# Layer norm of a projection stage spread between its splits, inputs loaded two batches ahead, and the attention stage's first loads and tables moved

## The chip, the cores and the metric

One core of a Trainium2 chip runs the whole program. The metric is the device time of one execution in microseconds (us); lower is better. The core has TensorE (PE, matrix products), VectorE (DVE), ScalarE (ACT), GpSimd (POOL) and SyncE (SP, which here issues nearly all DMAs). The engines run their own instruction streams and meet at semaphores.

## The reference

Sixteen sequences x of 1024 rows by 256 columns go through one transformer layer whose norms are modulated per sequence:

```python
mod = (silu(c) @ wmod).reshape(16, 6, 1, 256)
sa, ca, ga, sb, cb, gb = (mod[:, i] for i in range(6))   # ga, gb kept away from 0
h = layernorm(x) * (1 + ca) + sa
x = x + ga * attention(h)        # 16 heads of 16, relative positions in keys and values
h = layernorm(x) * (1 + cb) + sb
x = x + gb * mixture_of_depths_ffn(h)
```

The first norm and the products `Q = h Wq`, `K = h Wk`, `V = h Wv` are the work of the projection stage. The attention adds to each score the product of the query with a relative key, clipped at a distance of 32.

## The kernel before, in words

The program has three stages, one after the other, with a block of constants ahead of each: `setup_project` and `project`, `setup_attend` and `attend`, `setup_ffn` and `ffn`. A block ends only when all its engines have ended, so nothing of the next one is issued before.

**Projection** (`project`, line 237). One step per sequence (batch), in a loop that holds two, the last two written out. `xin` holds two batches. In a step PE fills PSUM banks in the order f = 0 to 13 (`fill`, line 518): eight fills of Q and K (two products of 512 columns per fill, in float32), two of the position constants (`wcT`, 16 rows), four of V. There are seven banks, `bank(f) = ps[f % 7]`, so fill f waits until fill f - 7 has been read (`bank_free`, line 549). Each Q, K or c fill is split into three bfloat16 parts:

- ACT: part 1 is the bank rounded (`split`, lines 466 and 468).
- DVE: `rest` is the bank minus part 1 (lines 388 and 391), in one of four `rest` buffers.
- ACT: part 2 is `rest` rounded (`split_again`, line 474). ACT takes split(f) and then split_again(f - 1).
- POOL: part 3 is `rest` minus part 2 (line 432), which gives the `rest` buffer back (`rest_free`).

V goes from its banks to `vout` by a DVE copy (line 402); the copies wait until POOL has done all ten part 3 (line 394), and with two `vout` buffers the third copy waits for the store of the first. SP stores the parts (lines 320 and 323) and V (line 328), in that order, and so V's stores are its last work in a step. At the head of a step SP first waits for `x_free` and `m_free`, loads x and the modulation of the next batch (lines 297 and 298), and then gives `parts_free`, without which ACT doesn't begin split(0) of the step (line 478).

The norm of the next batch is one block on DVE, `norm` (line 350), taken at f = `NORM_AT` = 3: eight `bn_stats` (line 355), eight `bn_aggr` (358), variance plus epsilon (360), a wait for POOL's inverse root (`root`, line 424), `nmr` (363), eight scalings `nrm` (369), and then `normed`. POOL takes `root` as the first thing in its step. PE turns `nrm` in four groups of four transposes (`turn`, line 510) behind the fills f in `TURN_AT` = 7, 9, 11, 13, through one bank `tp`; ACT writes each turned group to `hT` (line 454), behind the same f, or behind the last split_again where f is above 9. PE waits for all four at the end of the step (line 570).

**Constants of the attention** (`setup_attend`, line 656). SP loads three tables and waits for DVE; DVE makes the three parts of the relative keys (lines 700 to 710), subtracts the far relative value from `rvt` (line 712) and copies the identity (714); SP packs the parts into `rkp` by six DMAs (line 680) and waits for them. POOL writes the rows of ones of `kpk` (line 686).

**Start of the attention** (`attend`). SP loads q of four head groups (seven DMAs each, line 768 and 769), k of three (six each, line 774), and two of v (line 779), q0, q1 and k0 first. PE then makes 24 tables of query times relative key for the groups 0 and 1 (`table`, line 859), each of eight products of 64 columns into one bank, `SPARE`, which ACT copies to `dt` (`table_out`, line 1040) before PE may go on. Behind them stand 64 tiles of row scores of group 0 (line 903) with their maxima on DVE (line 1118), and only then the first regular step. POOL turns the loaded v into `vs` (line 1177).

Of the kernel before, what the change touches and what calls it, by code (L numbers as in the profile page):

```python
# [30 lines left out]
P = 128  # L31
# [205 lines left out]
def project(nc, io, dr, w, nbatch=B):  # L237

    with ExitStack() as ctx:
# [53 lines left out]
        NORM_AT = 3  # L293
        TURN_AT = (7, 9, 11, 13)
# [5 lines left out]
        @blk.sync  # L300
        def _(sp):
            load(sp, 0, 0)

            def step(b, p, last):
                if not last:
                    sp.wait_ge(x_free, 1)
                    sp.wait_ge(m_free, 1)
                    load(sp, b + 1, 1 - p)
                    sp.sem_inc(x_free, -1)
                    sp.sem_inc(m_free, -1)  # L310
                sp.wait_ge(parts_out[p], 16 * STORES)
# [22 lines left out]
            sp.sem_inc(x_free, 1)  # L334
            sp.sem_inc(m_free, 1)
            if nbatch > 2:
                with sp.Fori(0, nbatch - 2, 2) as b:
                    for p in range(2):
                        step(b + p, p, False)
            step(nbatch - 2, 0, False)  # L340
            step(nbatch - 1, 1, True)
            for p in range(2):
                sp.wait_ge(parts_out[p], 16 * STORES)

        @blk.vector
        def _(v):
# [3 lines left out]
            def norm(p, first):  # L350

                v.wait_ge(x_in[p], 16)
                v.sem_inc(x_in[p], -16)
                for t in range(NB):
                    v.bn_stats(stats[:, t], xin[:, p, t]).then_inc(dve_step, 1)
# [4 lines left out]
                v.tensor_scalar(veps[:], mv[:, :, 1], EPS, None, ALU.add).then_inc(var_ok, 1)  # L360
                v.wait_ge(rstd_ok, 1)
                v.sem_inc(rstd_ok, -1)
                v.scalar_tensor_tensor(nmr[:], mv[:, :, 0], -1.0, rstd[:], ALU.mult, ALU.mult).then_inc(dve_step, 1)
                v.wait_ge(dve_step, 2 * NB + 1)
                if not first:
                    v.wait_ge(nrm_free, 1)
                    v.sem_inc(nrm_free, -1)
                for t in range(NB):
                    v.tensor_scalar(nrm[:, t], xin[:, p, t], rstd[:, t:t + 1], nmr[:, t:t + 1],
                                    ALU.mult, ALU.add).then_inc(dve_step, 1)  # L370
                v.wait_ge(dve_step, 3 * NB + 1)
                v.sem_inc(normed, 1)
                v.sem_inc(x_free, 1)
                v.sem_inc(dve_step, -(3 * NB + 1))

            norm(0, True)
# [42 lines left out]
        def _(pool):  # L419
# [89 lines left out]
        def _(pe):  # L509
# [29 lines left out]
            for n in range(2 * KT):  # L539
                if n == 0:  # L540
# [4 lines left out]
            pe.sem_inc(normed, -1)  # L545
# [15 lines left out]
            def step(p, last):  # L561
                for f in range(FILLS):
                    bank_free(f)
                    fill(f, p)
                    if f in TURN_AT and not last:
                        if f == TURN_AT[0]:
                            pe.wait_ge(normed, 1)
                        turn(TURN_AT.index(f))
                if not last:
                    pe.wait_ge(tp_free, 2 * KT)  # L570
                    pe.sem_inc(tp_free, -2 * KT)
                    pe.sem_inc(normed, -1)
# [82 lines left out]

def setup_attend(nc, io, dr, w):

    with ExitStack() as ctx:
# [12 lines left out]
        def _(sp):  # L671
# [5 lines left out]
                         bass.AP(ext.tensor, 0, [[DK, P], [1, XW * DK]])).then_inc(loaded, 16)  # L677
            sp.wait_ge(split, 1)
# [10 lines left out]
        def _(v):  # L689
# [27 lines left out]
def attend(nc, dr, w, ngroups=B * NG):  # L717


    with ExitStack() as ctx:  # L720
# [23 lines left out]
        S_BANKS, ST_BANKS, RELV_BANK, SPARE = (2, 3), (6, 4, 5), 4, 7  # L744

        q_in, k_in = [sem(f"q_in{i}") for i in range(Q_BUFS)], [sem(f"k_in{i}") for i in range(K_BUFS)]
# [14 lines left out]
        bufs_free, ones_ok = sem("bufs_free"), sem("ones_ok3")  # L761
# [3 lines left out]
        def load_q(sp, g, b4):  # L765

            for n, part in enumerate(Q_PARTS):
                sp.dma_start(qpk[n * DK:(n + 1) * DK, b4], dr["q"][part, bass.ds(g * DK, DK)]).then_inc(q_in[b4], 16)
            sp.dma_start(qpk[ROWS:C_ROWS, b4], dr["c"][:, bass.ds(g * HB, HB)].rearrange("r h t -> r (h t)")).then_inc(q_in[b4], 16)

        def load_k(sp, g, b3):

            for n, part in enumerate(K_PARTS):
                sp.dma_start(kpk[n * DK:(n + 1) * DK, b3], dr["k"][part, bass.ds(g * DK, DK)]).then_inc(k_in[b3], 16)
# [28 lines left out]
        def _(sp):  # L803
            for g in range(UNIT):
                load_q(sp, g, g)
            load_k(sp, 0, 0)
            for g in range(UNIT, Q_BUFS):
                load_q(sp, g, g)
            for g in range(1, K_BUFS):
                load_k(sp, g, g)  # L810
# [26 lines left out]
            def step(g, i, first, left):  # L837
# [5 lines left out]
                if left >= 2:  # L843
                    sp.wait_ge(bufs_free, 1)
                    sp.sem_inc(bufs_free, -1)
                    if left >= 4:
                        load_q(sp, g + 4, i % Q_BUFS)
                    load_v(sp, g + 2)
                    if left >= 3:
                        load_k(sp, g + 3, i % K_BUFS)  # L850
# [7 lines left out]
        def _(pe):  # L858
            def table(f, b4):
# [113 lines left out]
            for f in range(DF):  # L973
                table(f, 0)
# [9 lines left out]
            pe.wait_ge(ones_ok, 2)  # L984
            pe.sem_inc(relv_free, 2)
# [53 lines left out]
        def _(act):  # L1039
            def table_out(f, b4):  # L1040
# [5 lines left out]
                src = bank(SPARE).rearrange("p (x h i) -> p h i x", h=UNIT * HB, i=NB)  # L1046
# [10 lines left out]
            for f in range(DF):  # L1057
                table_out(f, 0)
# [111 lines left out]
        def _(pool):  # L1170
# [14 lines left out]
            for b2 in range(2):  # L1185
                both_values(b2)

# [546 lines left out]
def build(nc, io, out, nbatch=B):  # L1734

    dr = scratch(nc)
    with ExitStack() as ctx:
# [9 lines left out]
        with ExitStack() as c2:  # L1747
            def sb(name, shape, dt=F32):
# [3 lines left out]
                     rvt=sb("rvt", [P, XW, DK]), rvb=sb("rvb", [P, 2, DK]))  # L1752
# [33 lines left out]
```

## Time and profile before

| | before |
|---|---|
| median of 3 runs | 6568.28 us |
| lowest, highest | 6564.5, 6569.17 us |
| the profiled execution | 6581.05 us |
| its span, first to last instruction | 6579.3 us |
| mean granted clock of PE in it | 0.949 |

The profile is of one execution, 12.8 us above the median of the three others; its span leaves out 1.75 us. On a line of the timeline the numbers are the start and the duration in us, the bracket tells how long the engine had stood idle and what released it. "PE", "DVE", "ACT", "POOL" are executed work; "SPq" is the issue of a DMA by SP.

### The profile page before, as it was taken

The numbers are of one execution on the slowest core, as the hardware profiler recorded it, in microseconds if no ns is written. First come the engines' busy times: TensorE is split into PE (matmuls) and PEld (weight loads), VectorE is DVE, ScalarE is ACT, GpSimd is POOL, SyncE is SP. The second block draws the span as 40 slices with busy tenths as digits, with TensorE's granted clock in tenths as the row PEclk, the third lists the DMA queues.
The fourth block names the chain that finished last, engine by engine and source line by source line (L and its number), as shares of the span: only waits on it lengthen the run. The fifth ranks groups of instructions, "written<-read, shape, count | busy, mean of one in ns | idle before, by whom it ended". The sixth has DMA issues, their size and how long they took to land. (4 is left out here: it accounts for less than half of the span.)

```text
span 6579.3 us, 164066 instructions
## 1 busy us (share of the span) xinstructions
PE 5981.0 (91%) x67980; PEld 3204.0 (49%) x67980; DVE 4328.4 (66%) x9393; ACT 3313.1 (50%) x5811; POOL 1251.9 (19%) x1295
## 2 busy tenths in 40 slices
PE   5777599999999999999999999999999999679887
PEld 2344255555455454454555554555555455345554
DVE  4555466666666676666766666666676666378885
ACT  2344165565555555555565555555555555422222
POOL 2333111111111111111111111111111111124343
PEclk7889599999999999999999999999999999889998
DMA  3344322222222222222222122222222221124443
GB/s 100 135 148 143 65 33 36 35 35 39 43 35 38 35 36 35 35 37 44 40 35 36 35 35 35 35 46 36 38 37 35 35 38 29 46 101 128 141 128 102
DMA packets 283094, 377.79 MB, mean 57 GB/s; under 512 B 131103, under 2 KB 218369, under 8 KB 269573
## 3 DMA queue, kind: packets, MB, share of 16 engines
q1 hardware_dynamic: 270084, 342.40, 24.1%
q0 software_dynamic: 12288, 25.21, 1.6%
q8 instruction: 521, 8.54, 0.6%
q14 instruction: 201, 1.64, 0.1%
HBM read 244.04 MB, written 129.62 MB: 57 GB/s over the span
## 5 line engine op out<-in xcount | busy, mean ns | idle before, releaser
L1118 DVE TENSOR_REDUCE tmax<-pp 128x1 f32<-128x512 f32 x4096 | 2770.7, 685 | 718.8 <-PE pp L903 657.6
L1083 ACT ACTIVATE prob<-pp 128x512 f32<-128x512 f32 x4096 | 2382.2, 598 | 1222.9 <-DVE pp L1155 774.7
L917 PE MATMUL pp<-qpk,kpk 98*128 98x512 bf16 (+5 forms) x6656 | 1653.7, 311 | 39.4 <-PEq L992 16.5
L903 PE MATMUL pp<-kpk,qpk 96*128 96x512 bf16 (+7 forms) x5632 | 1609.9, 330 | 43.1 <-DVE tmax L1118 20.9
L1155 DVE TENSOR_TENSOR pp<-pp,dt 128x160 f32<-128x160 f32 (+2 forms) x2560 | 797.3, 312 | 711.1 <-PE pp L917 695.7
L1195 POOL COPY dt<-prob 128x768 f32<-128x768 f32 (+2 forms) x640 | 433.1, 677 | 4190.6 <-PE pp L928 4190.6
L928 PE MATMUL pp<-prob,vs 128*17 128x512 f32 (+3 forms) x11264 | 1086.0, 486 | 7.6 <-PEq L1013 6.1
L917 PEld LDWEIGHTS pp<-qpk,kpk 98*128 98x128 bf16 (+1 forms) x6656 | 558.9, 100 | 830.5 <-ACT prob L1083 518.9
L903 PE MATMUL pp<-identb,dt 128*32 128x32 bf16 (+1 forms) x5632 | 806.4, 203 | 0.0
L903 PEld LDWEIGHTS pp<-kpk,qpk 96*128 96x128 bf16 (+1 forms) x5632 | 531.4, 100 | 495.1 <-DVE tmax L1118 324.4
L903 PEld LDWEIGHTS pp<-identb,dt 128*32 128x32 bf16 (+1 forms) x5632 | 447.9, 96 | 657.3 <-issue 545.1
L943 PE MATMUL pp<-dt,rvt 128*16 128x32 f32 x16384 | 526.7, 244 | 51.8 <-issue 51.6
L943 PEld LDWEIGHTS pp<-dt,rvt 128*16 128x16 f32 x16384 | 493.8, 107 | 114.3 <-issue 114.0
L876 PE MATMUL pp<-qpk,rkp 96*128 96x64 bf16 x6144 | 478.1, 234 | 56.1 <-PEq L866 40.7
L946 PE MATMUL pp<-dt,rvt 128*16 128x28 f32 x4096 | 513.0, 244 | 15.7 <-issue 15.5
L948 PE MATMUL pp<-dt,rvt 128*16 128x28 f32 x4096 | 509.3, 242 | 4.5 <-issue 4.4
L1048 ACT ACTIVATE dt<-pp 128x512 f32<-128x512 f32 (+1 forms) x768 | 443.2, 577 | 103.9 <-PE pp L876 95.2
L876 PEld LDWEIGHTS pp<-qpk,rkp 96*128 96x128 bf16 x6144 | 367.9, 111 | 129.9 <-issue 41.0
L1101 ACT ACTIVATE ctxs<-pp 128x512 f32<-128x512 f32 x128 | 77.8, 608 | 685.8 <-PE pp L948 685.8
L948 PEld LDWEIGHTS pp<-dt,rvt 128*16 128x16 f32 x4096 | 370.7, 118 | 11.6 <-issue 11.3
L946 PEld LDWEIGHTS pp<-dt,rvt 128*16 128x16 f32 x4096 | 354.8, 115 | 13.8 <-issue 13.7
L928 PEld LDWEIGHTS pp<-prob,vs 128*17 128x17 f32 x11264 | 266.4, 116 | 172.4 <-issue 150.7
(143 smaller groups left out, 4794.2 us busy)
## 6 DMA issues: line engine op xcount, KB each, us to landing
qpk<-q_parts SPq DMA_DIRECT2D x384, 128.0 KB
kpk<-k_parts SPq DMA_DIRECT2D x384, 128.0 KB, 7.3
xin<-in_L_attn_x_dram SPq DMA_DIRECT2D x32, 1024.0 KB, 5.8
rb<-recip_by_head SPq DMA_DIRECT2D x256, 128.0 KB, 2.7
q_parts<-part SPq DMA_DIRECT2D x96, 256.0 KB, 2.2
k_parts<-part SPq DMA_DIRECT2D x96, 256.0 KB, 2.3
v_by_block<-vout SPq DMA_DIRECT2D x128, 128.0 KB, 1.7
rb<-v_by_block SPq DMA_DIRECT2D x64, 256.0 KB, 7.2
```

The costliest lines, as they stand in the source:

```text
L876: mm = pe.matmul(out[:, k], w["rkp"][0:ROWS, at:at + P], q[:, a], start=True, stop=True)
L903: mm = pe.matmul(o, l, r, start=(n == 0), stop=(n == len(mms) - 1), skip_group_check=True)
L917: mm = pe.matmul(to, kpk[0:rows, b3, at:at + P], queries(qpk[0:rows, b4], h, lo, hi), start=(n == 0), stop=True, skip_group_check=True)
L928: mm = pe.matmul(ctxT[32 * h:32 * h + DK + 1, lo:hi], vs[:, b2, jb, :, far * HB + h], prob[:, q % RING * HB + h, lo - c * CH:hi - c * CH], ...
L943: pe.matmul(out[32 * q:32 * q + DK], w["rvt"][:, XW - 1 - x], win[:, :, :, x], start=True, stop=(0 < q < 3), skip_group_check=True)
L946: pe.matmul(out[0:DK, :, 1:NB], w["rvt"][:, XW - 1 - x], win[:, :, 0:NB - 1, x], start=False, stop=True, skip_group_check=True)
L948: mm = pe.matmul(out[96:96 + DK, :, 0:NB - 1], w["rvt"][:, XW - 1 - a], win[:, :, 1:NB, a], start=False, stop=True, skip_group_check=True)
L1048: act.activation(to[:, :, j0:j1, x0:x0 + XF], src[:, :, i0:i0 + j1 - j0, :], ACT.Copy).then_inc(dt_ok, 1)
L1083: act.activation(prob[:, q % RING * HB + t % HB], bank(ST_BANKS[t % 3]), ACT.Exp, scale=SCALE).then_inc(exp_ok, 1)
L1118: v.tensor_reduce(tmax[:, t // NC, t % NC:t % NC + 1], bank(S_BANKS[t % 2]), AX, ALU.max).then_inc(s_free, 1)
L1155: v.tensor_tensor(cols, cols, dt[:, i % Q_BUFS, h, jb, x0:x0 + hi - lo], ALU.add).then_inc(added, 1)
L1195: pool.tensor_copy(dt[:, b4, :, jb, x0:x0 + hi - lo], prob[:, s0:s0 + HB, lo - c * CH:hi - c * CH]).then_inc(pool_step, 1)
```

## The change

In the projection, the norm is cut up over the splits f = 0 to 9 of the step before: two `bn_stats` at each of f = 0 to 3, aggregation at 4, `nmr` and the first two scalings at 6, two scalings at each of 7 to 9. `normed` is given twice, once per half. POOL takes its root at f = 2. The turns stand behind the fills 9, 10, 11 and 12. SP loads x and modulation of batch b + 2 at the head of step b, and those of batches 0 and 1 ahead of all. In the attention, the loads of q0, q1 and k0 are issued in the block of constants, behind the three constant loads and ahead of the wait for DVE; the two subtractions on `rvt` go from DVE in that block to POOL behind its first two v groups; the first 24 tables go through the banks 4 to 7 in turn.

```diff
-        NORM_AT = 3
-        TURN_AT = (7, 9, 11, 13)
+        STATS_AT, SPREAD_AT, ROOT_AT, POOL_ROOT_AT = 0, 4, 6, 2
+        TURN_AT = (9, 10, 11, 12)
...
-            load(sp, 0, 0)
-
-            def step(b, p, last):
-                if not last:
+            for b in range(2):
+                load(sp, b, b)
+
+            def step(b, p, more):
+                if more:
                     sp.wait_ge(x_free, 1)
                     sp.wait_ge(m_free, 1)
-                    load(sp, b + 1, 1 - p)
+                    load(sp, b + 2, p)
...
+            def norm_beside(f, p):
+                if STATS_AT <= f < SPREAD_AT:
+                    for t in (2 * f, 2 * f + 1):
+                        stats_of(t, p)
+                if f == SPREAD_AT:
+                    spread_of_rows()
+                if f == ROOT_AT:
+                    root_taken(False)
+                if ROOT_AT <= f < ROOT_AT + NB // 2:
+                    for t in (2 * (f - ROOT_AT), 2 * (f - ROOT_AT) + 1):
+                        scaled(t, p)
 
             def step(p, last):
                 for f in range(QK + NC):
                     rows = P if f < QK else H
-                    if f == NORM_AT and not last:
-                        norm(1 - p, False)
+                    if not last:
+                        norm_beside(f, 1 - p)
                     v.wait_ge(part1_ok, f + 1)
...
             def step(p, last):
-                if not last:
-                    root()
                 for f in range(QK + NC):
                     rows = P if f < QK else H
+                    if f == POOL_ROOT_AT and not last:
+                        root()
                     pool.wait_ge(part2_ok, f + 1)
...
                     if f in TURN_AT and not last:
-                        if f == TURN_AT[0]:
-                            pe.wait_ge(normed, 1)
-                        turn(TURN_AT.index(f))
+                        n = TURN_AT.index(f)
+                        pe.wait_ge(normed, 1 + n // KT)
+                        turn(n)
...
+            for g in range(UNIT):
+                load_q(sp, dr, w, g, g)
+            load_k(sp, dr, w, 0, 0)
             sp.wait_ge(split, 1)
...
-            for r, (lo, hi) in enumerate(((0, XA), (XA, XW))):
-                done(v.tensor_tensor(w["rvt"][:, lo:hi], w["rvt"][:, lo:hi],
-                                     rvb[:, r].unsqueeze(1).broadcast_to([P, hi - lo, DK]), ALU.subtract))
+            v.wait_ge(split, 1)
...
+        EARLY_BANKS = (4, 5, 6, 7)
...
-            def table(f, b4):
+            def table(f, b4, banks=(SPARE,)):
...
-                else:
-                    pe.wait_ge(dt_ok, f)
-                out = bank(SPARE).rearrange("p (x n) -> p x n", x=XF)
+                if f >= len(banks):
+                    pe.wait_ge(dt_ok, f - len(banks) + 1)
+                out = bank(banks[f % len(banks)]).rearrange("p (x n) -> p x n", x=XF)
...
             for b2 in range(2):
                 both_values(b2)
+            for r, (lo, hi) in enumerate(((0, XA), (XA, XW))):
+                pool.tensor_tensor(w["rvt"][:, lo:hi], w["rvt"][:, lo:hi],
+                                   w["rvb"][:, r].unsqueeze(1).broadcast_to([P, hi - lo, DK]), ALU.subtract
+                                   ).then_inc(rvt_ok, 1)
```

## Rows read from the trace of the kernel before

**Rows 1.** The first line of the profile's page.
```profile
span 6579.3 us, 164066 instructions
```
**Rows 2.** Busy times by stretch: projection; row scores of group 0. Last: clock, DMA share, GB/s.
```profile
60.00:674.00 614.00, 470.95 (x1408) 242.75 (x1408) 324.91 (x639) 241.55 (x384) 222.21 (x176) 0.88 0.39 137
...
740.00:797.00 57.00, 46.03 (x178) 14.79 (x176) 43.06 (x67) 0.00 (x0) 2.62 (x3) 0.50 0.02 6
```
**Rows 3.** Timeline, PE's first fills of the steps 0, 6, 14 and 15.
```profile
77.12 9.65 PE L523 MATMUL ps<-hT,wqT 128*128 128x512 f32 x16 [1.99 <-PEq L553]
...
303.51 8.80 PE L523 MATMUL ps<-hT,wqT 128*128 128x512 f32 x16 [1.97 <-PEq L553]
...
605.60 7.11 PE L523 MATMUL ps<-hT,wqT 128*128 128x512 f32 x16 [1.80 <-PEq L553]
...
642.87 7.11 PE L523 MATMUL ps<-hT,wqT 128*128 128x512 f32 x16 [1.57 <-PEq L553]
```
**Rows 4.** Timeline of step 14, all engines, in part.
```profile
598.97 1.27 POOL L432 TENSOR_TENSOR part<-rest,part 16x512 bf16<-16x512 f32 x1 [0.26 <-POOL part L432]
...
606.01 1.07 DVE L402 COPY vout<-ps 128x512 f32<-128x512 f32 x1 [0.38 <-DVEq L399]
...
608.58 0.40 SPq L297 DMA_DIRECT2D xin<-in_L_attn_x_dram  x1
...
609.97 1.33 ACT L468 ACTIVATE part<-ps 128x512 bf16<-128x512 f32 x2 [5.36 <-ACTq L479]
...
614.24 2.71 DVE L355 BATCH_NORM_STATS2 stats<-xin 128x6 f32<-128x256 f32 x8 [0.59 <-DVEq L353]
...
618.02 1.64 POOL L424 TENSOR_TENSOR rstd<-veps,mhalf 128x8 f32<-128x8 f32 x1 [17.78 <-POOLq L423]
...
619.81 1.09 DVE L363 SCALAR_TENSOR_TENSOR nmr<-mv,rstd 128x8 f32<-128x8 f32 x1 [1.97 <-DVEq L362]
...
621.08 4.67 DVE L369 TENSOR_SCALAR nrm<-xin,rstd,nmr 128x256 f32<-128x256 f32 x8 [0.18 <-DVEq L367]
621.14 1.26 POOL L432 TENSOR_TENSOR part<-rest,part 128x512 bf16<-128x512 f32 x1 [0.26 <-POOL part L432]
...
629.29 1.15 POOL L432 TENSOR_TENSOR part<-rest,part 128x512 bf16<-128x512 f32 x1 [0.26 <-POOL part L432]
```
**Rows 5.** Busy times by stretch in step 14: PE, PEld, DVE, ACT, POOL, then clock.
```profile
619.60:625.80 6.20, 0.00 (x0) 0.00 (x0) 5.76 (x9) 0.00 (x0) 3.88 (x4) 0.93 0.33 127
625.80:630.00 4.20, 4.13 (x8) 1.30 (x9) 2.77 (x4) 3.10 (x6) 1.99 (x2) 0.50 0.00 0
```
**Rows 6.** Timeline of step 15, which has no norm: one subtraction, and V's fills.
```profile
646.49 0.69 DVE L391 TENSOR_TENSOR rest<-ps,part 128x512 f32<-128x512 f32 x1 [2.07 <-ACT part L468]
...
660.31 7.17 PE L535 MATMUL ps<-wvT,hT 128*128 128x256 f32 x32
```
**Rows 7.** Timeline of the constants and the start of the attention, in part.
```profile
682.03 0.43 DVE L700 MEMSET tab<- 16x446 f32 x1 [10.96 <-DMA rvt<-relv_ext]
...
692.61 2.65 SPq L768 DMA_DIRECT2D qpk<-q_parts  x6
...
708.14 0.62 PE L876 MATMUL pp<-qpk,rkp 96*128 96x64 bf16 x8 [40.66 <-PEq L866]
708.80 0.54 ACT L1048 ACTIVATE dt<-pp 128x448 f32<-128x448 f32 x1 [46.02 <-PE pp L876]
...
738.18 2.26 POOL L1177 TENSOR_TENSOR vs<-rb,rvb 128x512 f32<-128x512 f32 x2 [53.74 <-POOLq L1174]
...
739.46 0.59 PE L903 MATMUL pp<-kpk,qpk 96*128 96x128 bf16 x2 [0.88 <-PEq L883]
```
**Rows 8.** Busy times by stretch while the first groups are loaded; last DMA share and GB/s.
```profile
700.00:708.00 8.00, 0.00 (x0) 0.00 (x0) 0.00 (x0) 0.00 (x0) 0.00 (x0) 0.50 1.06 140
708.00:714.00 6.00, 3.10 (x40) 2.32 (x40) 0.00 (x0) 2.35 (x5) 0.00 (x0) 0.50 1.01 134
```
**Rows 9.** Landing times of the DMAs into `rb`, 700 to 900 us; the first v load is the longest.
```profile
DMA to landing us min/median/max: 2.6/2.8/24.9
```
**Rows 10.** The same for the six DMAs into `rkp`.
```profile
DMA to landing us min/median/max: 1.8/1.8/1.8
```

More of the change, by code:

```diff
@@ L333, in _ @@
                 sp.sem_inc(parts_out[p], 16 * STORES)
[L334 to L337, printed above, removed]
+            if nbatch > 4:
+                with sp.Fori(0, nbatch - 4, 2) as b:
                     for p in range(2):
-                        step(b + p, p, False)
-            step(nbatch - 2, 0, False)
-            step(nbatch - 1, 1, True)
+                        step(b + p, p, True)
+            for b in range(nbatch - 4, nbatch):
+                step(b, b % 2, b + 2 < nbatch)
             for p in range(2):
@@ L348, in _, with stats_of, spread_of_rows @@
                 v.sem_inc(v_out[r], 32)
[L350 to L355, printed above, removed]
+            def stats_of(t, p):
+                if t == 0:
+                    v.wait_ge(x_in[p], 16)
+                    v.sem_inc(x_in[p], -16)
+                v.bn_stats(stats[:, t], xin[:, p, t]).then_inc(dve_step, 1)
+            def spread_of_rows():
                 v.wait_ge(dve_step, NB)
@@ L360, in norm, with root_taken @@
                 v.tensor_scalar(veps[:], mv[:, :, 1], EPS, None, ALU.add).then_inc(var_ok, 1)
+            def root_taken(first):
                 v.wait_ge(rstd_ok, 1)
@@ L367, in norm, with scaled @@
                     v.sem_inc(nrm_free, -1)
[L368 to L376, printed above, removed]
+                v.wait_ge(dve_step, 2 * NB + 1)
+            def scaled(t, p):
+                v.tensor_scalar(nrm[:, t], xin[:, p, t], rstd[:, t:t + 1], nmr[:, t:t + 1],
+                                ALU.mult, ALU.add).then_inc(dve_step, 1)
+                if t % (NB // 2) == NB // 2 - 1:
+                    v.wait_ge(dve_step, 2 * NB + 1 + t + 1)
+                    v.sem_inc(normed, 1)
+                if t == NB - 1:
+                    v.sem_inc(x_free, 1)
+                    v.sem_inc(dve_step, -(3 * NB + 1))
+            for t in range(NB):
+                stats_of(t, 0)
+            spread_of_rows()
+            root_taken(True)
+            for t in range(NB):
+                scaled(t, 0)
+            def norm_beside(f, p):
[3 more added lines that the diff above has]
+                if f == SPREAD_AT:
+                    spread_of_rows()
+                if f == ROOT_AT:
[3 more added lines that the diff above has]
+                        scaled(t, p)
             def step(p, last):
@@ L539, in _ @@
             for n in range(2 * KT):
-                if n == 0:
-                    pe.wait_ge(normed, 1)
+                pe.wait_ge(normed, 1 + n // KT)
                 turn(n)
@@ L544, in _ @@
             pe.sem_inc(tp_free, -2 * KT)
-            pe.sem_inc(normed, -1)
+            pe.sem_inc(normed, -2)
             pe.sem_inc(nrm_free, 1)
@@ L571, in step @@
                     pe.sem_inc(tp_free, -2 * KT)
-                    pe.sem_inc(normed, -1)
+                    pe.sem_inc(normed, -2)
                     pe.sem_inc(nrm_free, 1)
@@ L653, with load_q, load_k @@
 Q_BUFS, K_BUFS = 4, 3
+def load_q(sp, dr, w, g, b4):
+    for n, part in enumerate(Q_PARTS):
+        sp.dma_start(w["qpk"][n * DK:(n + 1) * DK, b4], dr["q"][part, bass.ds(g * DK, DK)]).then_inc(w["q_in"][b4], 16)
+    sp.dma_start(w["qpk"][ROWS:C_ROWS, b4], dr["c"][:, bass.ds(g * HB, HB)].rearrange("r h t -> r (h t)")).then_inc(w["q_in"][b4], 16)
+def load_k(sp, dr, w, g, b3):
+    for n, part in enumerate(K_PARTS):
+        sp.dma_start(w["kpk"][n * DK:(n + 1) * DK, b3], dr["k"][part, bass.ds(g * DK, DK)]).then_inc(w["k_in"][b3], 16)
 def setup_attend(nc, io, dr, w):
@@ L744, in attend @@
         S_BANKS, ST_BANKS, RELV_BANK, SPARE = (2, 3), (6, 4, 5), 4, 7
-        q_in, k_in = [sem(f"q_in{i}") for i in range(Q_BUFS)], [sem(f"k_in{i}") for i in range(K_BUFS)]
+        EARLY_BANKS = (4, 5, 6, 7)
+        q_in, k_in = w["q_in"], w["k_in"]
         v_in, vraw_free = sem("v_in"), sem("vraw_free")
@@ L760, in attend @@
         d_full, dt_ok, pool_base = sem("d_full"), sem("dt_ok"), sem("pool_base")
-        bufs_free, ones_ok = sem("bufs_free"), sem("ones_ok3")
+        bufs_free, ones_ok, rvt_ok = sem("bufs_free"), sem("ones_ok3"), sem("rvt_ok")
         dve_step, pool_step, act_step = sem("dve_step3"), sem("pool_step3"), sem("act_step3")
         blk = ctx.enter_context(nc.Block())
[L765 to L774, printed above, removed]
         def load_v(sp, g):
@@ L803, in _ @@
         def _(sp):
-            for g in range(UNIT):
-                load_q(sp, g, g)
-            load_k(sp, 0, 0)
             for g in range(UNIT, Q_BUFS):
-                load_q(sp, g, g)
+                load_q(sp, dr, w, g, g)
             for g in range(1, K_BUFS):
-                load_k(sp, g, g)
+                load_k(sp, dr, w, g, g)
             sp.sem_inc(vraw_free, 1)
@@ L846, in step @@
                     if left >= 4:
-                        load_q(sp, g + 4, i % Q_BUFS)
+                        load_q(sp, dr, w, g + 4, i % Q_BUFS)
                     load_v(sp, g + 2)
                     if left >= 3:
-                        load_k(sp, g + 3, i % K_BUFS)
+                        load_k(sp, dr, w, g + 3, i % K_BUFS)
             run_steps(sp, step)
@@ L973, in _ @@
             for f in range(DF):
-                table(f, 0)
+                table(f, 0, EARLY_BANKS)
             pe.wait_ge(dt_ok, DF)
@@ L984, in _ @@
             pe.wait_ge(ones_ok, 2)
+            pe.wait_ge(rvt_ok, 2)
             pe.sem_inc(relv_free, 2)
@@ L1039, in _, with table_out @@
         def _(act):
-            def table_out(f, b4):
+            def table_out(f, b4, banks=(SPARE,)):
                 act.wait_ge(d_full, f + 1)
@@ L1045, in table_out @@
                 i0 = 1 if x0 >= R + P else 0
-                src = bank(SPARE).rearrange("p (x h i) -> p h i x", h=UNIT * HB, i=NB)
+                src = bank(banks[f % len(banks)]).rearrange("p (x h i) -> p h i x", h=UNIT * HB, i=NB)
                 to = dt[:, b4:b4 + UNIT].rearrange("p s h j x -> p (s h) j x")
@@ L1057, in _ @@
             for f in range(DF):
-                table_out(f, 0)
+                table_out(f, 0, EARLY_BANKS)
             def context_out():
@@ L1751, in build @@
                      kpk=sb("kpk", [C_ROWS, K_BUFS, HB * S], BF16), rkp=sb("rkp", [ROWS, TA + TB], BF16),
-                     rvt=sb("rvt", [P, XW, DK]), rvb=sb("rvb", [P, 2, DK]))
+                     rvt=sb("rvt", [P, XW, DK]), rvb=sb("rvb", [P, 2, DK]),
+                     q_in=[c2.enter_context(nc.semaphore(f"q_in{i}")) for i in range(Q_BUFS)],
+                     k_in=[c2.enter_context(nc.semaphore(f"k_in{i}")) for i in range(K_BUFS)])
             setup_attend(nc, io, dr, w)
```

3 lines of the change are left out of this document (1 added, 2 removed).

## The prediction

> **What bounds the kernel now.** I read the busy times by stretch first, to see how long each stage is and how busy its engines are: the projection takes 614 us and PE works in 471 of them, at a mean granted clock of 0.88; no engine is full [rows 2]. So this stage is bound by waits. Then PE's first fills: from the first fill of step 0 at 77.12 to that of step 15 at 642.87 are 565.75 us, or 37.72 us for each of 15 steps, and these 15 are the ones that carry a norm [rows 3]. Then the timeline of one such step, 605.60 to 642.87 [rows 4]. After 14 us of Q and K fills PE stands still from 619.60 to 625.80, because turn(0) wants the whole norm [rows 5]. The norm block runs on DVE from 614.24 to 625.75, 11.5 us in one piece, with 2 us of it waiting for POOL's root; meanwhile rest(3) and all behind it on DVE, ACT and POOL stand too. The stall also costs PE its clock: granted 0.50, that is 1.2 GHz, behind it, after being idle for 6.2 us [rows 5].
>
> The start of the attention is a chain of three: constants until about 692.6, loads of q0 and q1 until 708.14, and 24 tables until 739.46, in which PE and ACT take turns because there is one bank: (739.46 - 708.14) / 24 = 1.31 us each, of which PE 0.62 and ACT 0.54 to 0.60 [rows 7].
>
> **The projection, part by part.** I count one new steady step from T = 0, the end of the fourth V copy of the batch before, and follow what is late.
>
> 1. To split(0): from 607.08 to 609.97, 2.9 us, in which SP issues the last V stores and the load [rows 4]. Loading batch b + 2 instead of b + 1 moves no DMA: the same two are issued at the same place, and for steps 14 and 15 none. Being ready early is worth just the 0.59 us that the statistics waited for x [rows 4].
> 2. DVE now alternates rest(f), 0.69 us [rows 6], with two statistics, 2.71 / 4 = 0.68 us [rows 4]: 1.4 us per f. rest(0) starts at 2.9 + 0.8 = 3.7, so rest(3) ends at 3.7 + 3 x 1.4 + 0.7 = 8.6. The price of a statistic beside POOL's work isn't in the trace, as POOL was idle then. From below it is the 0.68; from above each of the three pairs that can meet a POOL subtraction waits for its remainder, at most 1.26 us, and a typical sum is 1 to 2 us per step. I take nothing, being nearest to rest(f), which runs in 0.69 beside POOL too, and keep 2 us for the range. The Trainium skill (SBUF — State Buffer, Who interferes with whom) says that a DVE instruction with at most one SBUF input outside the two-port modes does not contend with GpSimd; by it the statistics stay free, while by the upper end the step would be 2 us longer.
> 3. Aggregation and epsilon until POOL's root starts: 618.02 - 616.95 = 1.07; the root 1.64 [rows 4]. This makes 8.6 + 1.1 + 1.6 = 11.3. **Here is the new wait:** POOL has the root at f = 2 in its stream and DVE gives the variance only at f = 4. POOL has ended its second subtraction at about 8.1, and behind the waiting root stand its subtractions 2 to 9, with DVE's V copies behind the last one and all stores of the parts.
> 4. Eight subtractions at 1.26 + 0.26 = 1.52 for f = 2, 3, 8 and 9 and 1.15 + 0.26 = 1.41 for f = 4 to 7, less the last gap [rows 4]: 11.5, so 22.8.
> 5. From the end of the last subtraction to that of the fourth V copy: 600.24 to 607.08, 6.8 us [rows 4]. This gives 29.6.
> 6. `nmr` and the scalings now lie beside POOL's subtractions. Before, `nmr` took 1.09 and the eight scalings 4.67 us where POOL worked beside the first of them; those that POOL left alone were 0.33 us apart [rows 4]. Four pairs, each waiting for the rest of a subtraction of 1.15 to 1.26, are 2.5 us on average and 5 at most, mostly taken out of DVE's slack against POOL, whose pace is 1.4 to 1.5 and DVE's without waits 1.35. The last rest(9), and so the last subtraction, come some 0.9 later: 30.5.
>
> PE is no bound: Q, K 14.1, c 3.6, V 7.2 [rows 6] and turns 2.5 make 27.4 us at the full clock. Fills 0 to 6 are ahead of the splits. turn(0) waits for DVE's f = 7 (about 16.9, fill 9 ends at 16.3), turn(1) about 2 us for ACT, which must first do split_again(8). The wait at the end of a step, 1.57 to 1.97 [rows 3], nearly goes, since the last turn is ahead of the last V fill. Idle stretches of 2 us are the doubtful ones: at 303.51, behind 1.97 us, the first fills took 8.80 us, at 605.60, behind 1.80, they took 7.11 [rows 3]. I add 0.5 us: **31.0 us per step**, with 29.0 to 33.5 as bounds. The gain is (37.72 - 31.0) x 15 = 101 us, from 63 to 131.
>
> **The start of the attention.** Twenty DMA issues of some 0.42 us (0.44 for six at 692.61 [rows 7]) move ahead of SP's wait for DVE. SP issues until 675.5 + 8.9 = 684.4, and DVE's parts come at 687.2, so no issue is late. What is late next are the six small DMAs into `rkp`, for which the block waits. Before, they found an empty queue and landed in 1.8 us [rows 10]. Now 2.44 MB lie ahead of them in the same queue. A transfer behind others in this queue comes in its turn: the first v load, issued behind all of q and k, landed after 24.9 us against a median of 2.8 [rows 9]. The DMA engines are full at 134 to 140 GB/s in that stretch [rows 8]. From 682.0, when `rvt` has landed [rows 7], 2.44 MB / 137 GB/s = 17.8 us give 699.8, plus 1.8 is 701.6: the block ends there, not at 692.6, and PE starts its tables at about 702, 6 us earlier than at 708.14. Bounds: 695 (q0 and q1 in 12 us and `rkp` not held up) and 706.
>
> The tables: with four banks PE goes on while ACT copies, so they take the slower of 0.62 + 0.04 and 0.60 + 0.05: 24 x 0.66 + 0.8 = 16.6 instead of 31.3, a gain of 14.7, from 12 to 17. Together 739.46 becomes 718.7: **20.8 us**. The row scores behind them only shift. The subtractions on `rvt` on POOL: 3072 elements at 1.13 us per 512 [rows 7] are 6.8 us, behind the second v group, so until about 742; PE asks for them only after the row scores, at about 772. Should that cover go, 6.8 us. Taking them from DVE (4.2 us) gives nothing: the block waits for `rkp`.
>
> **Sum:** 101 + 21 = 122 us. Against the profiled execution, 6581.05 - 122 = 6459; its span is 6579.3 [rows 1]. The median of the runs is 12.8 us lower, and the same 122 us from it give **6446 us**, which is my forecast.
>
> **Rivals.**
> - *DVE and PE pay for the overlap.* Statistics and scalings wait for POOL in nearly each pair and PE falls to 1.2 GHz in the second half of most steps. For: `nmr` at 1.09 us; the clock behind a 2 us gap. Against: DVE has slack. A step of 34 us: (37.72 - 34) x 15 + 21 = 77, 6491 us.
> - *The early loads hold nothing up and the root is met sooner.* Tables from 695.5, a step of 29.5: 123 + 27 = 150, 6418 us. Against: the v load of rows 9.
> - *The clock rises in the tables.* Before, PE stood at 1.2 GHz from 693 to 797, with half its time idle in the tables, and in the row scores, 46 us busy of 57, still at 0.50 [rows 2, 8]. If tables without pauses raise it, row scores go from 0.82 us a tile (PE's pace) to DVE's 43.06 / 67 = 0.64: 64 x 0.18 = 11 us more, 6435 us. The busy row scores at 0.50 speak against it. The Trainium skill (TensorE: Matmul & The Clock Gate, Part 1: The HAM clock gate) has the clock rise after sustained matmul activity, which points to this rival; the row of the scores disagrees so far.
> - *Slower.* The mechanism is the shared use of DVE and POOL: if every POOL subtraction stops DVE for its whole length, ten times 1.26 is 12.6 us on a step of 29.6, 42.2 instead of 37.7, 67 us lost in 15 steps less 21 gained at the start: 6614 us. It decides from 9.5 us of such waits per step on. Against: rest(f) isn't stopped.
> - *The change does little,* because the norm's time is work and not waiting. Against: 6.2 us of PE idle per step.
>
> **Chances.** The forecast's case 0.62, with its own range of 6425 to 6470; paid overlap 0.16; nothing held up 0.08; the risen clock 0.09; slower 0.03; little change 0.02. The range takes in the first, the risen clock, most of the second and reaches toward the paid overlap: 6418 to 6486. A difference of 0.2%, 13 us, is what a measurement of this kernel can tell from none: faster 0.95, same 0.02, slower 0.03.
>
> **What would show it.** In the profile after: first fills 31 us apart; PE's 6.2 us gap replaced by two gaps of 1 to 2 us at turn(0) and turn(1); POOL waiting about 2 us for the variance at f = 2; V copies ending last in each step; the first table at about 702 and the first row score 16.6 us behind it; a landing of `rkp` above 10 us. Steps above 34 us, a first table before 697 or row scores at 2.4 GHz would make it wrong.

## The result, and the profile after

| | before | after |
|---|---|---|
| median of 4 runs | 6568.67 us | 6417.57 us |
| lowest, highest | 6564.5, 6569.17 | 6416.28, 6418.65 |
| profiled execution | 6581.05 | 6416.28 |

The ratio is 0.9772, with a 95% interval of 0.976 to 0.9783: 2.3% faster, 151 us by the medians. I had forecast 6446, so 122 us. The measured median lies 0.4 us below the low end of my range, 6418.

PE's first fills in the timeline of the changed kernel, against [rows 3]; steps 0, 7, 8, 9 and 15:

```profile
74.82 8.51 PE L545 MATMUL ps<-hT,wqT 128*128 128x512 f32 x16 [1.95 <-PEq L574]
...
286.93 7.10 PE L545 MATMUL ps<-hT,wqT 128*128 128x512 f32 x16
318.31 7.11 PE L545 MATMUL ps<-hT,wqT 128*128 128x512 f32 x16 [0.20 <-PEq L574]
348.66 7.11 PE L545 MATMUL ps<-hT,wqT 128*128 128x512 f32 x16
...
528.98 7.10 PE L545 MATMUL ps<-hT,wqT 128*128 128x512 f32 x16
```

(528.98 - 74.82) / 15 = 30.28 us per step instead of 37.72, and the fills behind a step's end take 7.1 us, at full clock. From fill to fill the 15 steps last from 27.7 to 33.0 us. Counted from the end of one fourth V copy to that of the next they are more alike, 28.9 to 31.0 us, most of them 30.3 and 30.8 in turns. The step from 318.31, all engines, in part, against [rows 4]:

```profile
319.89 1.07 DVE L424 COPY vout<-ps 128x512 f32<-128x512 f32 x1 [0.38 <-DVEq L421]
...
322.86 0.41 SPq L297 DMA_DIRECT2D xin<-in_L_attn_x_dram  x1
...
324.26 1.34 ACT L490 ACTIVATE part<-ps 128x512 bf16<-128x512 f32 x2 [7.06 <-ACTq L501]
...
326.71 1.28 POOL L454 TENSOR_TENSOR part<-rest,part 128x512 bf16<-128x512 f32 x1 [12.55 <-ACT part L496]
326.90 0.74 DVE L353 BATCH_NORM_STATS2 stats<-xin 128x6 f32<-128x256 f32 x2
...
330.41 1.64 POOL L446 TENSOR_TENSOR rstd<-veps,mhalf 128x8 f32<-128x8 f32 x1 [0.88 <-POOLq L445]
...
332.20 1.10 DVE L365 SCALAR_TENSOR_TENSOR nmr<-mv,rstd 128x8 f32<-128x8 f32 x1 [0.51 <-DVEq L364]
...
333.34 1.68 DVE L372 TENSOR_SCALAR nrm<-xin,rstd,nmr 128x256 f32<-128x256 f32 x2
...
336.88 0.66 PE L537 MATMUL tp<-ident,nrm 128*128 128x128 f32 x4 [1.06 <-DVEq L376]
...
341.59 0.63 PE L537 MATMUL tp<-ident,nrm 128*128 128x128 f32 x4 [2.33 <-ACT hT L476]
...
343.62 1.26 POOL L454 TENSOR_TENSOR part<-rest,part 16x512 bf16<-16x512 f32 x1 [0.93 <-ACT part L496]
```

From the end of the fourth V copy, 320.96: split(0) at 3.3, root at 9.5, last subtraction ended at 23.9. My chain had 2.9, 9.7 and 23.7. PE's gap of 6.2 us has become two, 1.06 and 2.33 us. The windows of the changed kernel (busy of PE, PEld, DVE, ACT, POOL; then clock, DMA share, GB/s) are of an earlier step, of this step, of the 24 tables, and of the row scores:

```profile
167.20:198.10 30.90, 28.27 (x90) 15.38 (x89) 21.98 (x41) 15.76 (x24) 14.51 (x11) 0.94 0.49 173
...
318.30:348.70 30.40, 26.65 (x89) 14.13 (x89) 21.52 (x40) 15.55 (x24) 14.56 (x11) 1.00 0.50 176
...
588.30:600.90 12.60, 11.26 (x192) 11.12 (x192) 0.91 (x1) 11.54 (x24) 0.00 (x0) 0.50 0.99 137
601.00:654.00 53.00, 45.95 (x176) 14.80 (x176) 42.24 (x65) 0.00 (x0) 11.18 (x6) 0.50 0.30 39
```

And the start of the attention in its timeline, against [rows 7], with the landing of the DMAs into `rkp`, against [rows 10]:

```profile
570.05 0.43 DVE L737 MEMSET tab<- 16x446 f32 x1 [12.87 <-DMA rvt<-relv_ext]
...
573.47 4.03 SPq L717 DMA_DIRECT2D rkp<-tabp  x6
...
588.34 11.26 PE L898 MATMUL pp<-qpk,rkp 96*128 96x64 bf16 x192 [34.74 <-PEq L888]
...
600.98 0.58 PE L925 MATMUL pp<-kpk,qpk 96*128 96x128 bf16 x2 [1.39 <-PEq L905]
...
624.24 6.81 POOL L1211 TENSOR_TENSOR rvt<-rvt,rvb 128x2560 f32<-128x2560 f32 x2 [0.34 <-POOLq L1204]
```

```profile
DMA to landing us min/median/max: 10.6/11.1/11.8
```

Where the 164.8 us between the two profiled spans lie, by landmarks of both timelines:

| stretch | before | after | less |
|---|---|---|---|
| to the first fill of step 0 | 77.12 | 74.82 | 2.3 |
| 15 steps with a norm | 565.75 | 454.16 | 111.6 |
| step 15 to the first table | 65.27 | 59.36 | 5.9 |
| 24 tables | 31.32 | 12.64 | 18.7 |
| row scores, to the first turn of the row maxima | 53.1 | 53.1 | 0.0 |
| attention loop, first to last of 64 turns | 4852.0 | 4826.3 | 25.7 |
| the rest | 934.7 | 934.2 | 0.5 |

The first five rows make 138.5 us. In the loop not one instruction was changed. POOL's subtractions on `rvt` took 6.81 us (forecast 6.8) and ended at 631, 23 us ahead of the first turn, so they held up nothing.

How far one profile can be trusted shows in the profiles of the experiments below. The 15 steps take 563.1 to 565.8 us in the five with the projection of before (mean 564.6), and 454.2 to 458.2 in the five with that of the changed kernel (mean 456.3). By the means they gain 108.3 us, 3 less than in the table. The first fill of step 0 comes at 75.0 to 77.1 in the five with the projection of before, and at 74.4 to 76.1 in the nine others, so the 2.3 us of the first row are for the most part scatter.

### The profile page after: what moved, and what is told of

Read it like the earlier page. It is cut to its first block and busy times, and to the rows that moved or that the text cites. A ratio compares the mean times of both kernels' runs of the same rounds, so it can differ in the third digit from the quotient of the medians.

```text
span 6414.5 us, 164034 instructions
## 1 busy us (share of the span) xinstructions
PE 5926.0 (92%) x67980; PEld 3184.8 (50%) x67980; DVE 4336.5 (68%) x9391; ACT 3321.3 (52%) x5811; POOL 1269.9 (20%) x1297
```

## The experiments

Below, "first table" is PE's first table and "turn" the transposition of the row maxima (two transposes per group); "loop" is the distance from the first to the last turn. Each run was timed against the kernel before on the same chip; medians from different chips aren't compared directly, as the kernel before itself had 6569 to 6583 us on them.

**One part alone: the projection.** The function `project` of the changed kernel in the kernel before.

> The projection of the changed kernel ahead of the unchanged attention. Theory of a sum of parts: the 15 steps with a norm take 30.3 us instead of 37.7, so the first table comes about 114 us earlier than at 708.1 (2 of it from ahead of step 0), and if the attention loop is indifferent to when it starts, its 63 distances between the turns of the row maxima stay 4852 us in the profile and the run takes 6568.7 - 114 = 6455 us. Rival, chance of phase: the granted clock's dips inside the attention loop fall elsewhere although not one line of it is changed; then the loop is up to 15 us off 4852 and the run as far off 6455.

Measured: ratio 0.9812 (0.9791 to 0.9833), median 6456.5 against 6574.8 on this chip. Steps of 30.36 us; first turn at 681.1, so 111.5 less than 792.6, where 114 were expected; loop 4843.9. The sum of parts holds ahead of the loop; 8 us less in the unchanged loop are the rival's. By the medians the part is worth 118 us, by the ratio 124 (110 to 137).

**One part alone: the loads and POOL's subtractions.** The changed attention with one bank, projection of before:

```diff
-        EARLY_BANKS = (4, 5, 6, 7)
+        EARLY_BANKS = (SPARE,)
```

> The projection of before; the early loads of q0, q1 and k0 and the subtractions on POOL, but all 24 tables through one bank. Theory: the six DMAs into rkp land some 11 us after issue behind 2.4 MB, so the first table comes 6 us earlier than before, tables still take 31.3 us, row scores start 6 us earlier, 6563 us if the loop stays. Rival, that the moved subtractions or the loads are what made the attention loop 26 us shorter in the profile: the loop is near 4826 here and the run near 6540.

Measured: 0.9973 (0.9962 to 0.9985); first table 58.9 us behind the first fill of step 15 instead of 65.3, tables in turns as before; first turn at 785.4, 7.2 less, of which 0.8 come from an earlier first fill of step 15. Loop 4843.9, not 4826. By the ratio the run is 18 us below before (10 to 25), by the medians 10, and not the 29 of the rival's 6540: the moved subtractions and loads alone don't make a loop 26 us shorter.

**One part alone: the banks.** In the kernel before:

```diff
-                    pe.wait_ge(dt_ok, f)
+                if f >= len(banks):
+                    pe.wait_ge(dt_ok, f - len(banks) + 1)
...
-                table(f, 0)
+                table(f, 0, EARLY_BANKS)
```

> Only the four banks for the first 24 tables. Theory: tables take 12.6 us instead of 31.3, so 18.7 us less until the row scores and 6550 us if the loop stays. Rival, that the loads still arriving (k1, k2, v) limit the tables: their landing is not needed by any table, so it would show only as a late k0; then the row scores start later than 720.8. If the loop depends on phase, up to 15 us off 6550.

Measured: 0.9981 (0.9971 to 0.9991); 12.5 us from the first table to the first row score:

```profile
705.73 11.26 PE L877 MATMUL pp<-qpk,rkp 96*128 96x64 bf16 x192 [40.52 <-PEq L867]
718.22 0.58 PE L904 MATMUL pp<-kpk,qpk 96*128 96x128 bf16 x2 [1.23 <-PEq L884]
```

Beside the loads in progress, a table costs 0.52 us. First turn at 773.5, 19.1 less; loop 4855.5, which gives 4 of it back by no line of the edit. Of the 18.7 us expected the run gains 12 by the ratio (6 to 19), 11 by the medians.

The three parts add to 111.5 + 7.2 + 19.1 = 137.8 us at the first turn, against 138.5 for the whole, but that close a fit is in part luck. In this profile the unchanged projection was 2.3 us quicker, and PE stood 2.1 us at the head of the row scores, at 718.9, for no wait that the profile shows. Counted from the first fill of step 15, the loads give 6.4 and the banks 16.8 us at the first turn, together 23.2 against 24.6 in the changed kernel. The times of the runs can't decide it: the medians of the three parts add to 140 us, their ratios to 154, and the whole gained 151.

**A small delay ahead of an unchanged loop.** At the end of `setup_attend`:

```diff
+            for _ in range(10):
+                done(v.memset(tab[:], 0.0))
```

> The kernel before with ten more memsets of 0.43 us on DVE at the end of the attention's constants; some 1.7 us of them are hidden behind the landing of rkp, so the attention starts 3 us later. Theory that the loop is indifferent: 6571.7 us, distances between the turns as before. Phase theory: the dips of the granted clock in the loop lie elsewhere, and the loop differs from before by more than 4 us, in either direction.

Measured: 1.0016 (1.0006 to 1.0025), median 6586.8 against 6574.8: 12 us. From the first fill of step 15 to the first turn it is 154.6 us instead of 149.7, so the delay was 4.9 and not 3, while the projection happened to be 4 us shorter in this profile. Its loop, 4853.9, is near before's. The theory of an indifferent loop misses the medians by 7 us (by the ratio the run is 10.5 us above before, 4 to 16), and the phase theory isn't shown by this profile.

**x only one batch ahead.** In the changed kernel, with the first loads and the two grants of `x_free` and `m_free` as before:

```diff
-                    load(sp, b + 2, p)
+                    load(sp, b + 1, 1 - p)
```

> The changed kernel, with x and modulation loaded only one batch ahead, as before the change. My prediction gave the early load just the 0.59 us that the statistics had waited. Theory: that held only with the norm at f = 3; with statistics at f = 0 the load, issued about 1.9 us after the fourth V copy and 5.3 us under way, holds up rest(0), which starts at 8 instead of 4, so each step of the 15 is some 4 us longer, 34.4 us, and the run takes about 60 us more than the changed kernel. Rival, the spread alone carries the gain: within 10 us of the changed kernel.

Measured: 0.986 (0.9843 to 0.9876); steps of 34.32 us. From its timeline, the end of the V copies, the load and what waits for it:

```profile
315.95 1.07 DVE L425 COPY vout<-ps 128x512 f32<-128x512 f32 x1 [0.38 <-DVEq L422]
318.51 0.41 SPq L297 DMA_DIRECT2D xin<-in_L_attn_x_dram  x1
...
319.91 1.33 ACT L491 ACTIVATE part<-ps 128x512 bf16<-128x512 f32 x2 [6.79 <-ACTq L502]
323.98 0.75 DVE L354 BATCH_NORM_STATS2 stats<-xin 128x6 f32<-128x256 f32 x2 [6.96 <-DVEq L353]
324.65 0.67 DVE L414 TENSOR_TENSOR rest<-ps,part 128x512 f32<-128x512 f32 x1
```

split(0) is there at 319.91, but rest(0) stands behind the first statistics until 324.65, 7.6 us behind the copy that ended at 317.02. The early load is worth 4.0 us a step once the statistics stand at f = 0, and the cut-up norm without it the other 3.4 of the 7.4 us. The early load with the norm still in one piece was not run, nor were the places of the turns tried by themselves.

**POOL's root one subtraction later.**

```diff
-        STATS_AT, SPREAD_AT, ROOT_AT, POOL_ROOT_AT = 0, 4, 6, 2
+        STATS_AT, SPREAD_AT, ROOT_AT, POOL_ROOT_AT = 0, 4, 6, 3
```

> The changed kernel with POOL's root at f = 3 instead of 2. Theory that POOL's chain sets the step and its wait for the variance (0.9 us a step in the profile after) is part of it: POOL does a subtraction of 1.3 us in that wait, the wait goes, 0.9 us a step less, 13 us in all. Rival: DVE's scalings wait for a root that comes 0.6 us later, and the step stays at 30.3 or grows by 0.5.

Measured: 0.977 (0.9754 to 0.9787); steps of 30.38. In the step shown POOL's wait shrinks from 0.88 to 0.35:

```profile
332.83 1.27 POOL L454 TENSOR_TENSOR part<-rest,part 128x512 bf16<-128x512 f32 x1 [0.26 <-POOL part L454]
333.10 1.03 DVE L360 TENSOR_SCALAR veps<-mv 128x8 f32<-128x8 f32 x1
...
334.45 1.64 POOL L446 TENSOR_TENSOR rstd<-veps,mhalf 128x8 f32<-128x8 f32 x1 [0.35 <-POOLq L445]
```

The rival holds. The variance now comes while POOL works and takes 1.03 us instead of 0.17, and the root starts 10.5 us behind the fourth V copy instead of 9.5. Yet the last subtraction ends 23.8 us behind that copy, as before (23.9). POOL's wait was not worth its length: in this step POOL waits 0.79 and 0.92 us for ACT's part 2 further on, which itself waits for DVE's `rest`.

**Leave for the next split ahead of the V stores.** In SP's step of the changed kernel (`parts_given` holds the three lines taken out, and is called once ahead of the first step too):

```diff
-                sp.wait_ge(parts_out[p], 16 * STORES)
-                sp.sem_inc(parts_out[p], -16 * STORES)
-                sp.sem_inc(parts_free, 1)
                 for m in range(QK // 2):
...
                 sp.sem_inc(parts_ok, -(QK + NC))
+                if not last:
+                    parts_given(1 - p)
                 for f in range(NB // 2):
```

> The changed kernel, but SP gives ACT leave for split(0) of the next batch (parts_free) ahead of the V stores of this one, not behind them and the load. Theory of the chain (V copies, then 3.3 us until split(0), then the norm pieces, root, eight subtractions, V copies): split(0) comes before the last V copy, rest(0) follows it at once, and 2.5 to 3 us per step go, until PE with 27.4 to 28 us of work is the bound: steps of 27.8, 35 us less in all, if the clock stays up. Rival, PE and its turns are already the bound at 30.3: no change.

Measured: 0.9721 (0.9705 to 0.9737); steps of 28.47 us, the first turn at 625.1 instead of 654.1. Its timeline and window:

```profile
307.44 1.08 DVE L429 COPY vout<-ps 128x512 f32<-128x512 f32 x1 [0.38 <-DVEq L426]
307.70 0.75 ACT L495 ACTIVATE part<-ps 128x512 bf16<-128x512 f32 x1 [3.11 <-PE ps L550]
...
309.44 0.75 DVE L358 BATCH_NORM_STATS2 stats<-xin 128x6 f32<-128x256 f32 x2 [0.91 <-DVEq L357]
310.11 0.67 DVE L418 TENSOR_TENSOR rest<-ps,part 128x512 f32<-128x512 f32 x1
```

```profile
305.70:334.20 28.50, 27.02 (x89) 14.37 (x90) 21.04 (x40) 16.24 (x24) 14.56 (x11) 1.00 0.53 189
```

split(0) now waits for PE and not for SP, rest(0) comes 1.6 us behind the last V copy instead of 4.1, and PE is busy 27.0 of 28.5 us. Behind split(0) five more of ACT's splits wait for PE's fills, by 0.34 to 0.97 us. The chain was as I had drawn it, and PE is nearly the bound from here, though at 28.5 and not 27.8: it still stands 1.12 us for a turned group.

**The small DMAs on another queue.** In `setup_attend` of the changed kernel:

```diff
+        @blk.scalar
+        def _(act):
+            act.wait_ge(split, 1)
             for n, part in enumerate(K_PARTS):
-                sp.dma_start(w["rkp"][n * DK:(n + 1) * DK], (tp1, tp2, tp3)[part][:]).then_inc(packed, 16)
+                act.dma_start(w["rkp"][n * DK:(n + 1) * DK], (tp1, tp2, tp3)[part][:]).then_inc(packed, 16)
```

> The changed kernel with the six DMAs into rkp issued by ACT, so that they are not behind q0, q1 and k0 in SP's queue. Theory that the queue's order holds them up: they land in 2 to 3 us instead of 11, the block ends at about 580 instead of 587.9, and the first table comes when q1 has landed, between 583 and 588. Rival, that the engines are simply full (share 1.0) and whatever is issued then is late: landing stays near 10 us and the first table at 588.3.

Measured in two executions only: 0.9765 (0.9745 to 0.9784), no difference from the changed kernel. First table 57.6 us behind the first fill of step 15, 1.8 less; and the landing:

```profile
rkp<-tabp ACTq DMA_DIRECT2D x6, 13.9 KB, 9.4
```

The rival holds: 9.4 us on a queue of their own. The order within SP's queue isn't the cause, or only of the 1.7 us between 11.1 and 9.4.

**Less volume ahead of them.** k0 becomes the first load of the attention itself:

```diff
                 load_q(sp, dr, w, g, g)
-            load_k(sp, dr, w, 0, 0)
             sp.wait_ge(split, 1)
```

> The changed kernel with only q0 and q1 loaded early; k0 is the first load of the attention itself. Theory that the volume ahead of the six DMAs into rkp holds them up, whichever queue they are in: 0.79 MB less at 137 GB/s is 5.7 us, so rkp lands some 5 us after issue instead of 11, the first table comes 5 to 6 us earlier against the first fill of step 15 (53.6 instead of 59.4 us behind it), and k0 lands in time for the row scores 12.6 us later. Rival, the delay is in these small DMAs themselves or k0 comes too late: no gain at the first row score (72.0 us behind the first fill of step 15 in the changed kernel).

Measured: 0.9766 (0.975 to 0.9782). Landing, and the start of the tables:

```profile
rkp<-tabp SPq DMA_DIRECT2D x6, 13.9 KB, 5.7
```

```profile
584.99 11.26 PE L898 MATMUL pp<-qpk,rkp 96*128 96x64 bf16 x192 [28.83 <-PEq L888]
597.48 0.58 PE L925 MATMUL pp<-kpk,qpk 96*128 96x128 bf16 x2 [1.23 <-PEq L905]
```

The first fill of step 15 is at 531.55 here, so 53.4 us to the first table (expected 53.6) and 65.9 instead of 72.0 to the first row score: 6 us gained, and k0 is in time. It is the volume under way. The time of the whole run can't show 6 us here: its ratio is 0.9766 against 0.9772, well within the intervals.

**Both together.**

> parts_free given early and only q0 and q1 loaded early. If both work and add, the first turn of the row maxima comes at 625.1 - 5.5 = 619.6 us, and the run is 27 + 5.5 us below the changed kernel: a ratio to before of about 0.971. Rival: the attention loop varies by as much as the 5.5 us and hides it.

Measured: 0.9721 (0.9704 to 0.9737), median 6385.4 where the kernel with k0 late alone had 6419.0 on the same chip. First turn at 620.6, 33.5 us earlier than in the changed kernel. This is the lowest ratio found, below those of both kernels; it can't be told from f3's, so the last 5 us are seen in the profile only.

**The loop behind a true delay.** Ahead of the memsets, 15 of them here, DVE waits for `rkp`, in either kernel:

```diff
+            v.wait_ge(packed, 16 * len(K_PARTS))
+            for _ in range(15):
+                done(v.memset(tab[:], 0.0))
```

> The changed kernel with 15 memsets on DVE behind the landing of rkp, which start the attention 7 us later. Theory that the loop's 25 us between the two profiles are chance of phase: the loop falls anywhere from 4826 to 4856. Theory that something of the change shortens the loop: it stays between 4826 and 4844, as in the five profiles so far that hold the early loads.

> The kernel before with the same 15 memsets behind the landing of rkp, 7 us later. Chance of phase: loop anywhere from 4826 to 4856, the run 7 us plus or minus 12 above before. Something of the change: the loop stays at 4844 to 4856, as in the four profiles so far with the attention's start unchanged in its loads, and the run is about 7 us above before.

Measured, with the first turn 7.9 and 9.1 us later behind the first fill of step 15: changed kernel 0.978 (0.9764 to 0.9797), loop 4824.5; kernel before 1.0005 (0.9996 to 1.0015), loop 4837.2. The first lies 1.5 us below what either theory allowed and can't tell them apart. The second is below 4844, where the theory that something of the change shortens the loop wanted it at 4844 to 4856. By the ratios this delay of 9.1 us costs 3 us (-3 to 10), while e4's 4.9 us cost 10.5 (4 to 16): longer delays don't cost more here, though the intervals overlap.

## Why the prediction was right or wrong

**Right: what bound the projection and how the change frees it.** The chain through V copies, SP, the norm pieces, the root and eight subtractions is there almost to the half microsecond: 30.5 without my surcharge, against 30.35 in the step shown. f3 cuts it at SP and the step follows. PE's 6.2 us gap became the two small ones that I named.

**A term too high: the surcharge for the clock.** I added 0.5 us for PE falling to 1.2 GHz behind idle stretches of 2 us. In the step shown the granted clock was 1.00 throughout, with gaps of 1.06 and 2.33. In five of the 15 steps it did fall, for 3.4 us each, as in the window from 167.20 with its 0.94. There PE is busy 1.5 us longer (28.27 against 26.75 from 348.70 to 379.50), but the step is not: 30.89 against 30.82 us. From V copy to V copy none of the five is longer than 31.0 us. So PE had room for it, because the chain over DVE and POOL sets the step, and a price for the clock did not belong in that chain. The mean is 30.28 against my 31.0: 11 us over 15 steps, the largest error among the terms of the sum.

**A price wrong for a known mechanism: the tables.** I took 0.66 us per table from the durations of a single table and a single copy. In a run they follow closer than that: 24 copies took 11.54 us, 0.48 each, and 24 times eight products 11.26, 0.47 each, at the same granted clock of 0.50. That a lone duration holds a way through the engine, which a run pays only once, is my reading of it. 12.6 instead of 16.6 us, 4 us more gained.

**Right in time, wrong in mechanism: the late `rkp`.** I had 702 for the first table, 6 us ahead of before; it was 5.9. But I explained it by the order in SP's queue. f4 has the same DMAs on ACT's queue and they still take 9.4 us, while g1 takes 0.79 MB away and they take 5.7. The volume was the right basis for the sum, the queue was not the cause.

**Wrong: the worth of the early load.** I gave it 0.59 us a step, from a norm at f = 3. f1 shows 4.0 us a step, 61 us in 15, more than half of the projection's gain: it is what lets the statistics stand at f = 0. The sum didn't suffer, because I reckoned the new step with x at hand.

**Half right: POOL's wait for the variance.** Forecast about 2 us (1.6 by my own chain: from 8.1 to 9.7), measured 0.88 (from 8.6 to 9.5), and f2 shows that taking 0.5 of it away gains nothing.

**The open price: statistics beside POOL.** They took 0.74 to 0.75 us per pair whether POOL worked beside them, as at 326.90, or not, as at 321.88 in the same step. Pairs and `rest` together follow each other at 1.26 us per f, where I had 1.4: it is the lower end, and what I took. The Trainium skill (SBUF — State Buffer, Who interferes with whom) has it so for an instruction with one SBUF input outside the two-port modes, and this row agrees. The scalings did pay: 6.2 us for the four pairs, against 4.67 before, and `nmr` again 1.1. The rival of paid overlap fell: the step was 30.3 and not 34 us, and the scalings' surplus, like the clock's short falls, did not show in it beyond the 0.9 us that I had allowed.

**The risen clock in the tables** fell: 0.50 through tables in which PE was busy for 11.3 of 12.6 us, and through the row scores. The Trainium skill (TensorE: Matmul & The Clock Gate, Part 1: The HAM clock gate) would have it rise after sustained matmul activity; in these rows it did not.

**Missing in my sum: the attention loop.** The gain was 151.1 us and not 122. Of the 29 us between, 10.8 are the steps, by the two profiles, 4.0 the tables and 2.3 the stretch ahead of step 0. The rest, some 12.6 (151.1 less the 138.5 ahead of the loop), is left to the attention loop, for which I had put nothing; with the means of the profiles above for the steps and the first fill it is nearer 17. It is 25.7 us shorter between the two profiles. In 14 profiles the loop, whose code is the same in all, takes 4825 to 4856 us. The granted clock is at 1.2 GHz for 163 us inside the loop before and for 137 after; over the 14 the two go together (correlation 0.74), with exceptions: the longest loop, e3's, has 142. The window from the first turn to the last, in the kernel before:

```profile
792.60:5644.60 4852.00, 4707.83 (x62679) 2456.47 (x62680) 3296.62 (x6803) 2805.99 (x4962) 709.83 (x816) 0.98 0.22 36
```

and in the changed one:

```profile
654.10:5480.40 4826.30, 4692.09 (x62679) 2447.72 (x62680) 3298.27 (x6803) 2806.86 (x4962) 711.21 (x816) 0.99 0.22 36
```

DVE, ACT and POOL are as busy in both; PE is busy 16 us longer before, at 0.98 instead of 0.99, and idle 10 us longer. So the loop goes in the main with the time that PE spends at 1.2 GHz; why PE idles less is open. That the start's phase sets it is only argued: g4, with no other edit than a delay, had the loop 15 us below before's, 4837.2. What stays open: the five profiles without the early loads have 4837 to 4856 us, the nine with them 4825 to 4844. Their means, 4848.5 and 4835.2, differ by 13 us, with a scatter of 8 in each. Whether a part of the 12.6 us is owed to the change for good isn't settled; that the moved subtractions and loads alone bring 26 us is refuted by e2. So the median came out at the edge of my range by two misses in the terms of the sum and by a stretch that I had put at nothing without a reason.

## What to carry to other kernels

A block of work that an engine does in one piece in the middle of a pipeline may be worth cutting up over its slack, and then its input must be there one stage earlier: here each was about half of the gain, and the prefetch looked worthless as long as the block stood late. Price a run of like instructions by the distance of their starts, not by the duration of a lone one. And when a pipeline is freed, follow the chain once around: here the next bound was a permission that one engine gave behind its stores, worth another 27 us by moving three lines.

## What the runs showed of the hardware that I had not expected

- Six DMAs of 14 KB landed in 1.8 us with nothing under way, in 11.1 behind 2.4 MB in the same queue, in 9.4 from another engine's queue with the same 2.4 MB under way, and in 5.7 with 1.6 MB.
- A loop of 4840 us whose code doesn't change varies by 31 us over 14 profiles, with 114 to 166 us of it at half the clock.
- A DVE instruction on 128x8 elements took 0.17 us with POOL idle (`nmr` at 65.07 in the kernel before, the variance in the changed one), and 1.03 (variance, f2) or 1.10 (`nmr`) beside a subtraction of POOL. In these rows it ended when POOL's ended: in f3 `nmr` began later in the subtraction and took 0.69.

```profile
317.06 1.28 POOL L459 TENSOR_TENSOR part<-rest,part 128x512 bf16<-128x512 f32 x1
...
317.68 0.69 DVE L370 SCALAR_TENSOR_TENSOR nmr<-mv,rstd 128x8 f32<-128x8 f32 x1
```
